# The turn of z1 moved ahead of the router's products in a fused metaformer and top-2 expert layer

### What does this kernel compute?

```
t = _ln(t, ln0_g, ln0_b)
y1 = _ln(t, ln1_g, ln1_b)
t = t + einsum('btc,oc->bto', sigmoid(y1) * y1, W_out)
y2 = _ln(t, ln2_g, ln2_b)
wht = einsum('btc,oc->bto', y2, W_whiten)
k = square(relu(einsum('btc,hc->bth', wht, W_key)))
kv = einsum('bth,ch->btc', k, W_value)
t = t + sigmoid(einsum('btc,oc->bto', wht, W_recep)) * kv
...
x = x + block(ln_c(x)) + block of the transposed image, transposed back
z = ln(tokens of x)
router_probs = softmax(z @ router_w + router_b)
top_p, top_i = top_k(router_probs, 2)
y = tokens + sum over the two chosen experts of top_p * (z @ expert_w + expert_b)
```

### Which lines change?

In each step TensorE makes the turn of z1, with its two waits, before the router's products instead of after them. The instructions and the waits of each part stay the same, and the other engines' programs are not touched.

```diff
@@ step() of TensorE
                 if isinstance(s, int) and s - 5 in (GROUPS - 2, GROUPS - 1):
                     turn_sum((turn_a, turn_b)[s - 3 - GROUPS], s - 5, last_y_turned)
 
+                g = s - 1
+                if live(g):
+                    wait_for(pe, z1_ready, g)
+                    wait_first(pe, (z3_lo_ready, s - 4, 1, 0), (silu_ready, s - 2, 1, 0))
+                    turn(turn_b, lambda t: z1[:, t, :], z1_turned)
+
                 g = s - 4
                 if live(g):
                     wait_for(pe, z3_full_ready, g)
...
                         last = pe.matmul(hidden[1][j * BLOCK:(j + 1) * BLOCK, 0:P], full_rout[:], tokens_of(z3_full, j),
                                          start=True, stop=True, tile_position=(0, j * BLOCK))
                     last.then_inc(router_done, 1)
-
-                g = s - 1
-                if live(g):
-                    wait_for(pe, z1_ready, g)
-                    wait_first(pe, (z3_lo_ready, s - 4, 1, 0), (silu_ready, s - 2, 1, 0))
-                    turn(turn_b, lambda t: z1[:, t, :], z1_turned)
 
                 def multiply_key():
```

### What did one profiled run look like?

How to read it: one execution, slowest core, us unless ns; L and a number is a source line. 1 busy time by engine, 2 the same in 40 slices (tenths; PEclk the granted TensorE clock), 3 DMA queues, 4 the chain that set the end, 5 groups by cost and what they waited for, 6 DMA issues and landing times.

```text
span 2050.3 us, 49316 instructions
## 1 busy us (share of the span) xinstructions
PE 2023.1 (99%) x13464; PEld 1764.7 (86%) x13464; DVE 1910.1 (93%) x6170; ACT 1841.3 (90%) x4484; POOL 1120.7 (55%) x1553
## 2 busy tenths in 40 slices
PE   7999999999999999999999999999999999999998
PEld 6888888888888888888888888888888888888887
DVE  6899999999999999999999999999999999999977
ACT  4899999999999999999999999999999999999885
POOL 2355555555555556555555555555555555555553
PEclk9999999999999999999999999999999999999999
DMA  3499999999999999999999999999999999999987
GB/s 75 88 180 189 189 180 188 187 183 185 189 185 182 188 187 180 191 187 182 184 188 187 180 190 185 181 187 189 184 184 188 187 180 191 184 184 186 186 160 137
DMA packets 240792, 365.83 MB, mean 178 GB/s; under 512 B 27251, under 2 KB 159603, under 8 KB 224756
## 3 DMA queue, kind: packets, MB, share of 16 engines
q0 software_dynamic: 90864, 296.79, 75.9%
q1 hardware_dynamic: 146736, 67.24, 14.7%
q10 hardware_dynamic: 3156, 1.39, 0.3%
HBM read 35.01 MB, written 33.55 MB: 33 GB/s over the span
## 4 chain that ended last, share of the span: by engine, by line
PE 94%; DMA 3%; ACT 1%; issue 1%; POOL 1%; DVE 1%; SPq 0%; DVEq 0%; POOLq 0%; ACTq 0%
PE psum L443 21%; PE psum L374 17%; PE psum L373 17%; PE psum L372 17%; PE psum L408 9%; PE psum L510 6%; PE psum L525 5%; DMA weighted<-weighted 2%; PE psum L465 2%; PE psum L380 1%; ACT z L568 0%; POOL rstd L1000 0%; DMA ident<-in_identity 0%; ACT weighted L667 0%; DVE weighted L903 0%
## 5 line engine op out<-in xcount | busy, mean ns | idle before, releaser
L903 DVE TENSOR_TENSOR weighted<-psum,gates 128x1024 f32<-128x1024 f32 x384 | 465.1, 1212 | 42.5 <-PE psum L374 30.6
L443 PE MATMUL psum<-wvalue,squared 128*128 128x128 f32 x4096 | 500.9, 276 | 1.3 <-ACT squared L634 1.3
L443 PEld LDWEIGHTS psum<-wvalue,squared 128*128 128x128 f32 x4096 | 479.3, 192 | 1.5 <-ACT squared L634 1.5
L568 ACT ACTIVATE z<-t,shift,rstd 128x128 f32<-128x128 f32 x1024 | 424.3, 507 | 16.0 <-POOL shift L1003 12.8
L372 PE MATMUL psum<-exp_hi,z_hi 128*128 128x512 f32 x1024 | 414.7, 405 | 1.0 <-DVE weighted L903 1.0
L954 POOL DMA_DIRECT2D weighted<-weighted x377 | 405.9, 1077 | 4.5 <-issue 4.4
L374 PE MATMUL psum<-exp_hi,z_lo 128*128 128x512 f32 x1024 | 404.9, 395 | 0.0
L373 PE MATMUL psum<-exp_lo,z_hi 128*128 128x512 f32 x1024 | 403.7, 394 | 0.0
L1000 POOL TENSOR_TENSOR rstd<-var_eps,minus_half 128x12 f32<-128x12 f32 (+1 forms) x129 | 290.1, 2249 | 160.0 <-DVE var_eps L757 160.0
L629 ACT ACTIVATE relu<-psum 128x512 f32<-128x512 f32 x512 | 304.4, 595 | 19.2 <-PE psum L374 7.3
L634 ACT ACTIVATE squared<-relu 128x512 f32<-128x512 f32 x512 | 308.3, 631 | 0.0
(11 more groups left out here) (99 smaller groups left out, 3724.1 us busy)
## 6 DMA issues: line engine op xcount, KB each, us to landing
weighted<-weighted POOLq DMA_DIRECT2D x125, 1024.0 KB, 8.8
weighted<-weighted POOLq DMA_DIRECT2D x126, 512.0 KB, 6.1
x_in<-in_x SPq DMA_DIRECT2D x512, 64.0 KB, 3.2
t<-x_tok POOLq DMA_DIRECT2D x128, 256.0 KB, 5.9
weighted<-weighted POOLq DMA_DIRECT2D x126, 256.0 KB, 6.6
weighted<-x POOLq DMA_DIRECT2D x126, 256.0 KB, 3.8
out<-y_out SPq DMA_DIRECT2D x504, 64.0 KB, 1.7
raw_exp<-in_expert_w ACTq DMA_DIRECT2D x1, 512.0 KB
```

The source lines that it names most:

```text
L443: last = pe.matmul(value[:, t * C:(t + 1) * C], squared[:, j, t * P:(t + 1) * P], wvalue[:, j, :], start=(j == 0), stop=(j == HB - 1))
L568: last = act.activation(dst[:, t, :], src[:, t, :], ACT.Identity, bias=shift[:, row, t:t + 1], scale=rstd[:, row, t:t + 1])
L903: dve.tensor_tensor(weighted[:, q, :, t * C:(t + 1) * C], expert_pairs[t % PAIRS].rearrange("p (e c) -> p e c", e=E), gates[:, t, :].unsqu ...
```

### How long did it take before?

| | |
|---|---|
| time, median of 3 runs | 2049.61 us (2049.29 to 2052.06) |
| the profiled execution: its time, its span | 2052.11 us, 2050.3 us |
| TensorE products, busy | 2023.1 us (99%) |
| VectorE busy | 1910.1 us (93%) |
| ScalarE busy | 1841.3 us (90%) |
| GpSimd busy | 1120.7 us (55%) |
| granted TensorE clock, mean | 0.996 of full speed |
| TensorE's share of the chain that ended last | 94% |

### What did the forecast say?

TensorE was taken to bound every step. The 0.15 us gap leaves the turn and returns 0.047 us longer at the key product: 5.9 us over 125 steps, less overlap, +5 us, giving 2054.5 us, 8 times in 10 between 2040 and 2065.

### Faster or slower?

About level: a run takes 0.36% more time than it did.

| | before | after |
|---|---|---|
| time, median of 7 runs each | 2050.32 us (2049.01 to 2052.06) | 2056.95 us (2056.11 to 2059.22) |
| ratio to before, 95% interval | | 1.0036 [1.0025, 1.0046] |
| span of the profiled execution | 2050.3 us | 2055.6 us |
| one step, router to router, mean of some 107 steps | 15.547 us | 15.587 us |

The change makes the kernel slower by 6.6 us, 0.36%. The step is 0.040 us longer; over 128 groups that is 5.1 us. The two profiled executions differ by 5.3 us, in time as in span: the one of before took 2052.06 us, the longest of its seven, the one of after 2057.39 us.

The account below looks back on a forecast made before the run.

Parts of the forecast that it names:

- The turn falls to 0.44 us: At the turn of z1, now following the value products: it would fall from 0.59 us to 0.44 us.
- The key product meets the same gap, 0.047 us longer: At the first key product, now behind the router: same gap, load of 189 ns instead of 142, growing by 0.047 us.
- The waits hold: z3_lo ends at 1010.57, before the turn at 1010.8; logits end about 1012.1, before the second key product's load, 1012.18.
- The earlier silu gives TensorE nothing: The silu comes earlier, but TensorE gains nothing, since attention does not wait for it.
- The strongest way to a faster kernel: Gap belongs to the turn behind the router, key products escape it: 19 us less, 2031 us; chance of faster overall 0.27.
- 0.047 us over 125 steps, less a little where it overlaps: Growth of the gap at the router's exit over 125 full steps: 5.9 us, less a little overlap, so +5 us.

### Why was the prediction right?

The forecast was 2054.5 us, slower by about 5; measured were 6.6 us more, 2056.95 against 2050.32 us, ratio 1.0036 with an interval of 1.0025 to 1.0046. The range held it and the mechanism was the right one: the gap moved to the new neighbour and grew with the neighbour's weight load.

The main cause: behind the router's four products, which use 32 columns of the array each, TensorE's loader sits idle for 0.20 us before it loads the weights of the next full-width product, and that load then delays the product. This gap does not belong to the turn that stood there. Before the change it was 0.15 us, in front of a transposed tile whose load takes 142 ns; after it, 0.20 us, in front of a key product whose load takes 189 ns. The step grew by 0.040 us, 5.1 us over 128 groups. The loader's idle time is the same 0.198 us a step before and after; what differs is the length of the load behind it.

- "The turn falls to 0.44 us": it did, from 0.59, in every full step that was read.
- "The key product meets the same gap, 0.047 us longer": it ends 0.43 us after the router instead of 0.23 us after the turn. With one tile of the turn put back behind the router the gap was 0.15 us again and the kernel took 2050.26 us against 2050.46 us before, though the router still started 0.33 us later than at first. In that kernel's one profile the step was 15.567 us, against 15.547 before and 15.587 after the change, so there half of the growth stays, nearly all of it in the key products, without a cause that the runs show. With the router moved between the value products, f32 with a load of 192 ns and no wait behind the router, the gap was 0.20 us there and the time 2058.12 us. With the router's weights padded to full width, so that nothing narrow ran, there was none: the first key product ended 0.23 us after the router. That kernel took 2082.77 us, because the router itself then takes 0.89 us instead of 0.36.
- "The waits hold": logits was the narrow place, foreseen with under 0.15 us to spare. It held the second key product for 0.2 us in the whole kernel after, 0.9 us before; in the step that was read it ended at 1013.42 us and that product's load began at 1013.54, so 0.12 us were left.
- "The earlier silu gives TensorE nothing": ScalarE's idle time before `relu` rose from 7.3 to 32.0 us instead, and the attention products still follow the key products without a gap.
- The strongest way to a faster kernel, 2031 us, asked that the gap be the turn's own. It is not: every full-width product that was put first behind the narrow router showed it.
- "0.047 us over 125 steps, less a little where it overlaps": 0.047 x 125 is 5.9 us, of which the forecast took off about 1 us without a number for the overlap. The step bears the deduction out in size, 0.040 us and not 0.047: the gap grew by 0.045 us, and the other eleven key products took 0.005 us less. That this is an overlap is not shown. The medians differ by 6.6 us, interval 5 to 9; the 1.5 us above the step's 5.1 us are no larger than the scatter of each kernel's runs, about 3 us.

The Trainium skill, in "TensorEngine Tiling (Array Packing)", section "Key Properties", says that changing the tiling mode drains TensorE. At the exit from the router the trace agrees as far as it can: the loader sits idle 0.20 us between the last narrow load and the next full-width one, in all five kernels with the narrow router, with three kinds of followers, and not at all where the router is not tiled. At the entry no cost shows: the router takes 0.356 us whether value products or a turn stand before it. The page gives no price; here it was 0.15 to 0.20 us at the exit. The runs do not separate how much of that is the drain and how much the open load: the gap came out within about 0.01 us of the load's own mean duration each time, but loads of only two lengths were tried (139 to 142 and 189 to 192 ns), and the load starts some 0.07 us before the modelled end of the narrow products.

### What carries over to other kernels?

Where products in narrow tiles stand among full-width ones, look at the loader's nameless idle time behind them, and ask what follows: here the gap at this border did not vanish when another neighbour was moved there, it took the size of the new neighbour's weight load (0.15 us for a load of 142 ns, 0.20 us for one of 189 or 192 ns). It is worth trying the product with the shortest load behind the narrow ones (here one transposed tile was enough to bring the time back to 2050.26 us), and before hoping to win such a gap, find in the trace whether it belongs to the work that shows it or to what stands ahead. In this kernel, whose chain runs along TensorE nearly without a break, delivering earlier to another engine was worth nothing: ScalarE only waited longer, 32.0 us instead of 7.3.

### What did the runs show that was not expected?

The pace of the expert products depends on data. Three of the router's four products were given weights of zeros, so that three quarters of the logits were zero; the expert products' own inputs and program were the same. The 24 products of a step then took 5.460 us instead of 5.585, 2.2% less, the twelve key products 2.947 instead of 2.978, and the kernel took 2038.01 us, 0.9% under the changed kernel's 2056.95 and 0.6% under the kernel before. The same zeros with the router at full width gave 5.459 us. Both kinds of products read f32r; the value products, in f32, took 3.573 us a step with and without the zeros. In the changed kernel the expert products take 0.229 to 0.242 us each, in a pattern that repeats every seven products; with the zeros all from the fourth to the last but one take 0.227 us. The granted clock was 1.00 in the stretches from 300 to 900 and from 900 to 1500 us with and without the zeros, so the clock does not show it. The zeros change the gates, and by them what VectorE and ScalarE write and the transfers add up beside these products; whether one of these slows them, and which, was not tried.
